# Adaptive norm, folded attention and experts on eight cores: first biases in PSUM, a norm by halves, routing for both halves, turned products first

## The chip, the cores and the metric

The kernel runs on eight cores of one Trainium2 chip, one batch element of 256 tokens and 128 channels on each, with no traffic between cores. The time is the device time of the slowest core in microseconds (us). On a core, TensorE (PE in the profile; its weight loads are PEld) multiplies into PSUM, VectorE (DVE), ScalarE (ACT) and GpSimd (POOL) work elementwise, and SyncE (SP) and ACT issue DMA transfers. Each engine works through its own list in order and waits on semaphores.

## The reference

`mod` is silu(c) @ wmod, in six parts: shift and scale of two norms (sa, ca, sb, cb) and two gates (ga, gb), whose size is at least 0.25.

```python
h = _layernorm(x) * (1 + ca) + sa
x = x + ga * attention(h)      # 12 layers
h = _layernorm(x) * (1 + cb) + sb
x = x + gb * experts(h)
```

The attention of a layer is linear: qkv = x @ Wqkv.T + bqkv, 16 heads of 8 channels, att = q k^T * scale without a softmax, y = att v, x = y @ Wproj.T + bproj + x.

The experts: gate scores are softmax(h @ Wg.T) over 8 experts, the two largest are kept, divided by their sum, and out is the sum over the experts of (a * sigmoid(b)) @ Wo.T + bo, weighted by the kept score, where a and b are the halves of h @ W1[e].T + b1[e].

## The kernel before

**Attention without tokens.** Since there is no softmax, a layer needs of the tokens only 128x128 matrices. w is the normalised x plus one, in two halves of 128 tokens (NT = 2). `gram` (in `gram_bank`) is w^T w, and `ones_g` the column sums of w, the same in each row. From them come u0_t, and from the scale and shift t0_t. Then 12 layers run over matrices: t and u carry the state, k and q come from t, gv and gq from u, m = k^T gv masked by heads, s = m^T q, gs = m^T gq, and s and gs go back into k, gv, t and u of the next layer, through products of the weights made ahead (`weights_ahead`). PSUM keeps sums, and DVE copies them out with the biases added: `copy_k`, `copy_gv`, `copy_t`, `copy_u`. POOL builds the bias tiles ahead of them (`bias_tiles`: gv_bias, gq_bias, u_bias). At the end a (128x130) is applied to the tokens once.

**The front.** SP loads x (L178), then the weights of layer 0 in two parts, layers 1 and 2, the k and v biases of layers 2 and 3 spread over all partitions (`load_biases`, L176), layer 3, more biases, and so on, all in one queue. ACT loads c with two parts of wmod (L604), the columns of biases, and one row with the k and v biases of layers 0 and 1 into the first partition of a cleared tile. DVE takes mean and variance of x, POOL the root (L227), DVE and ACT make the two halves of w (L753, L622). TensorE, after warming products, adds the column sums, `gram` and a product of ones by the row of biases (`rows_bank`), which ACT copies to `bkv_sb` (L625). DVE makes u_shift (L764) and u (L768). TensorE multiplies k, q, gv, gq of layer 0; DVE adds the biases on the way out (L777, L858); the first m product opens the layer loop.

**The middle.** After the loop TensorE multiplies the shift and scale of the second norm (`mod2_bank`), adds x to the token banks by a product with the identity (`residual`), and applies a to both halves, twice each: into `attn_act` for ACT, which squares and sums (L694) and takes the root (L697), and into `attn_dve` for DVE, which copies (L918), inverts the root (L920) and scales an identity by it (L923). One product with this diagonal turns and scales a half (`turned_z`). DVE rounds it to h_hi (L928), ACT writes h_t (L704), DVE the difference h_lo (L933). The copies xc1 also feed x1 on POOL (L313).

**The experts.** Seven experts by two halves are 14 units. A unit is three products of 512 columns (h_hi by the high and the low part of the weights: `hidden_high`; h_lo by the high part: `hidden_low`) onto a bias in one of six PSUM slots. The bias comes by a product (`bias`) or, for units 6, 7, 9, 11 and 13 (`BY_ACT`), by a copy of ACT (L721), both after a gate has freed the slot. ACT takes the sigmoid (L709), DVE gates (L950). The logits of both halves are products of h_t; the routing on DVE finds the two kept experts (L960 to L983) ahead of the first gate. POOL adds the experts (L322). The eighth expert is multiplied the other way round, with its results turned (`turned_part`, `turned_product`). `acc` is turned by TensorE, copied by ACT (L731), multiplied by Wo with the gate (`main_banks`), and DVE puts everything together (L1008, L1021, L1026). SP stores half 0 and ACT half 1.

## Time and profile before

| | us |
|---|---|
| median of 3 runs | 72.01 (71.91 to 72.07) |
| the profiled execution | 71.9 |
| its span, slowest core (4) | 70.1 |
| spans of the eight cores | 69.5 to 70.1 |
| busy: PE | 65.4 (93%) |
| busy: DVE, ACT, POOL | 42.2, 38.5, 42.1 |

The span is the time from the first to the last instruction of a core; the rest of the execution's time lies around it. Busy times are sums over the span, and say nothing of which wait ends last; for that the chain of waits is followed back from the last instruction. The mean granted clock of TensorE on core 4 is 0.997 of full speed. A stretch in the chain that names one engine is a stretch in which each instruction waited only for the one before it on that engine. TensorE's pair of passes for one fp32 product counts as two instructions. Instructions overlap in their engine's pipeline, so that two operations of 0.4 us can take 0.7 together.

### The profile page before, as it was taken

The page shows a single profiled execution, that of the slowest core. Times are in us where ns is not written, and L with a number is a line of the kernel's source. Part 1 is how long each engine was busy: PE and PEld are TensorE (multiplying, and loading weights), DVE is VectorE, ACT ScalarE, POOL GpSimd, SP SyncE. Part 2 cuts the span into 40 slices and gives each one's busy share as a digit, 9 for nine tenths or more (in the row PEclk, how much of TensorE's full clock was granted, in tenths as well). Part 3 has the DMA queues.
Part 4 walks back from the last instruction along what each step waited for, and adds up shares of the span by engine and source line. Part 5 has one row for each costly group of instructions (what it writes and reads, how often), then busy time and mean ns, then how long its engine had stood idle before and what let it go on. Part 6 is the DMA issues. An engine that isn't in the chain of part 4 may idle for free.

```text
span 70.1 us, 1482 instructions; the slowest of 8 cores (69.5 to 70.1 us)
## 1 busy us (share of the span) xinstructions
PE 65.4 (93%) x457; PEld 58.9 (84%) x457; DVE 42.2 (60%) x162; ACT 38.5 (55%) x120; POOL 42.1 (60%) x77
## 2 busy tenths in 40 slices
PE   4996989999999999999999999999999999999950
PEld 4985779999999999999999999889658768889940
DVE  0046185545472828685766858772757999777570
ACT  0654244255344264868685944774982796777400
POOL 6308146057969274999999998398330049995000
PEclk9999999999999999999999999999999999999998
DMA  0889999899999999899730000000000000000002
GB/s 0 178 151 245 255 281 258 234 334 341 375 165 297 299 304 323 270 315 309 276 87 6 0 0 0 0 9 0 0 0 5 0 0 0 0 0 0 9 0 75
DMA packets 5258, 9.46 MB, mean 135 GB/s; under 512 B 1393, under 2 KB 2545, under 8 KB 4994
## 3 DMA queue, kind: packets, MB, share of 16 engines
q1 hardware_dynamic: 4816, 9.15, 46.0%
q10 hardware_dynamic: 434, 0.21, 1.1%
q8 instruction: 4, 0.07, 0.5%
q14 instruction: 4, 0.03, 0.1%
HBM read 9.23 MB, written 0.13 MB: 134 GB/s over the span
## 4 chain that ended last, share of the span: by engine, by line
PE 85%; DMA 5%; DVE 3%; issue 1%; POOL 1%; DVEq 1%; POOLq 0%
PE bank L328 83%; DMA x_sb<-x 5%; PE bank L331 2%; POOL rstd L227 1%; DVE stats L741 1%; DVE u_t L768 1%; DVE u_shift L764 1%; DVEq L45 0%; DVE w L753 0%; DVE base L1021 0%; DVE mean_var L744 0%; DVE var_eps L746 0%; DVE out_sb L1026 0%; DVEq L763 0%; POOLq L230 0%
## 5 line engine op out<-in xcount | busy, mean ns | idle before, releaser
L777 DVE SCALAR_TENSOR_TENSOR k<-bkv_sb,bank 128x128 f32<-128x128 f32 x12 | 3.4, 286 | 10.1 <-PE bank L328 10.1
L254 POOL TENSOR_SCALAR gq_bias<-ones_g,bq_left 128x128 f32<-128x128 f32 x9 | 5.4, 601 | 6.6 <-ACT bq_left_mean L646 6.6
L250 POOL TENSOR_SCALAR gv_bias<-bkv_sb,g_col 128x128 f32<-128x128 f32 x11 | 6.6, 603 | 3.0 <-ACT g_col L630 2.3
L659 ACT ACTIVATE s<-bank 128x128 f32<-128x128 f32 x12 | 3.3, 277 | 9.0 <-PE bank L328 8.9
L257 POOL TENSOR_SCALAR u_bias<-ones_g,beta 128x128 f32<-128x128 f32 x10 | 7.6, 760 | 0.0
L950 DVE SCALAR_TENSOR_TENSOR gm<-bank,kept,sig 128x256 f32<-128x256 f32 x14 | 6.4, 480 | 1.6 <-ACT sig L709 1.5
L328 PE MATMUL bank<-w_sb,tu 128*128 128x128 f32 x44 | 6.9, 275 | 0.0
L328 PE MATMUL bank<-w_sb 128*128 128x256 f32 x22 | 6.6, 381 | 0.0
L328 PE MATMUL bank<-tu,w_sb 128*128 128x128 f32 x42 | 6.5, 275 | 0.0
L709 ACT ACTIVATE sig<-bank 128x256 f32<-128x256 f32 x14 | 5.2, 378 | 2.3 <-PE bank L328 2.3
L328 PEld LDWEIGHTS bank<-w_sb,tu 128*128 128x128 f32 x44 | 6.0, 192 | 0.1
L638 ACT ACTIVATE w_ahead<-bank 128x256 f32<-128x256 f32 x11 | 4.2, 383 | 3.5 <-PE bank L328 3.5
L328 PE MATMUL bank<-w_hi,h_hi 128*128 128x512 f32 x14 | 5.7, 409 | 0.0
L328 PE MATMUL bank<-w_hi,h_lo 128*128 128x512 f32 x14 | 5.6, 402 | 0.0
L322 POOL TENSOR_TENSOR acc<-acc,gm 128x256 f32<-128x256 f32 x8 | 5.6, 733 | 0.0
L328 PEld LDWEIGHTS bank<-tu,w_sb 128*128 128x128 f32 x42 | 5.6, 192 | 0.0
L328 PE MATMUL bank<-gv,k 128*128 128x128 f32 x24 | 5.5, 312 | 0.0
L328 PE MATMUL bank<-w_lo,h_hi 128*128 128x512 f32 x14 | 5.6, 397 | 0.0
L328 PE MATMUL bank<-ones 128*128 128x128 f32 x20 | 4.4, 400 | 1.0 <-POOL ones L213 1.0
L873 DVE TENSOR_TENSOR m<-bank,head_mask 128x128 f32<-128x128 f32 x12 | 3.5, 292 | 2.9 <-PE bank L328 2.9
L284 POOL TENSOR_TENSOR w_lo<-w_sb,w_hi 128x512 fp32r<-128x512 f32 x4 | 5.1, 1270 | 0.0
L651 ACT ACTIVATE w_hi<-w_sb 128x512 fp32r<-128x512 f32 x8 | 5.0, 625 | 0.0
(199 smaller groups left out, 184.4 us busy)
## 6 DMA issues: line engine op xcount, KB each, us to landing
w_sb<-w_layer SPq DMA_DIRECT2D x11, 320.0 KB, 11.1
w_sb<-w_t SPq DMA_DIRECT2D x2, 1024.0 KB, 16.6
bkv_sb<-b_kv SPq DMA_DIRECT2D x2, 512.0 KB, 10.9
b_wide<-b_sel SPq DMA_DIRECT2D x1, 1024.0 KB, 12.8
bkv_sb<-b_kv SPq DMA_DIRECT2D x1, 256.0 KB, 8.4
wmod_sb<-wmod_rest SPq DMA_DIRECT2D x1, 256.0 KB, 18.5
w_sb<-w_layer SPq DMA_DIRECT2D x1, 192.0 KB, 4.6
c_mod_sb<-c_mod ACTq DMA_DIRECT2D x1, 128.5 KB, 3.3
```

What stands on the lines that cost most here:

```text
L250: nc.gpsimd.tensor_scalar(gv_bias[:, layer, :], bkv_sb[:, layer, SECOND], g_col[:], None, ALU.mult).then_inc(S["gv_bias_ready"], 1)
L254: nc.gpsimd.tensor_scalar(gq_bias[:, layer, :], ones_g[:], bq_left[:, layer:layer + 1], None, ALU.mult).then_inc(S["gq_bias_ready"], 1)
L257: nc.gpsimd.tensor_scalar(u_bias[:, layer, :], ones_g[:], beta[:, layer:layer + 1], None, ALU.mult).then_inc(S["u_bias_ready"], 1)
L284: nc.gpsimd.tensor_tensor(w1_lo[:, e, :], w1_sb[:, e, :], f32(w1_hi[:, e, :]), ALU.subtract).then_inc(S["low_by_pool"], 1)
L322: nc.gpsimd.tensor_tensor(acc[:, t], before, gm[:, e, t], ALU.add).then_inc(S["acc_step"], 1)
L328: return nc.tensor.matmul(dst, lhs_t, rhs, start=start, stop=stop, skip_group_check=True)
L638: nc.scalar.activation(w_ahead[:, layer % AHEAD, :], spare_bank[:, BOTH], ACT.Copy).then_inc(S["ahead_ready"], 1)
L651: nc.scalar.activation(w1_hi[:, e, :], w1_sb[:, e, :], ACT.Copy).then_inc(S["w1_rounded"], 1)
L709: nc.scalar.activation(sig[:, n % SLOTS, :], unit_slots[:, n % SLOTS, H:H1], ACT.Sigmoid).then_inc(S["sig_ready"], 1)
L777: nc.vector.scalar_tensor_tensor(out=k[:], in0=bkv_sb[:, layer, FIRST], scalar=1.0 / P, in1=k_bank[:, FIRST], op0=ALU.mult, op1=ALU.add).t ...
L873: nc.vector.tensor_tensor(m[:], m_bank[:, FIRST], head_mask[:], ALU.mult).then_inc(S["m_ready"], 1)
L950: nc.vector.scalar_tensor_tensor(out=gm[:, e, t, :], in0=unit_slots[:, n % SLOTS, 0:H], scalar=kept[:, t, e:e + 1], in1=sig[:, n % SLOTS, ...
```

## The change

- The k and v bias of layer 0 enter PSUM by small products (`plus_inv` by the row, and `ones_g` by the row) onto the products of k and gv, and DVE only copies. The product by 512 columns and ACT's copy of it are gone. Layer 1's biases get a load of their own on SP, spread over all partitions, and layer 3's weights move ahead of the biases of layers 2 and 3. The column sums of both halves come ahead of `gram`.
- x is loaded, and out stored, with two neighbouring tokens in one partition instead of tokens 128 apart.
- The middle norm runs half by half: `attn_act` and `attn_dve` of a half one after the other, squares, root, copy, inverse and diagonal of half 0 and then of half 1. DVE writes h_t itself. POOL makes x1 after h_lo.
- The high products of the second unit are issued ahead of the logits.
- The routing compares both halves in one operation with broadcast operands.
- x1_bo is made between the last gates; the products of the turned expert are all issued ahead of the main ones, and DVE adds them in that order.

Its core, by engine:

```diff
 # SP
-            sp.dma_start(x_sb[:], x.rearrange("(t p) c -> p t c", p=P)).then_inc(S["x_in"], 16)
+            sp.dma_start(x_sb[:], x.rearrange("(p t) c -> p t c", t=NT)).then_inc(S["x_in"], 16)
...
             load_layer(2)
+            load_biases(1, 2, "bkv_first_in")
+            load_layer(3)
             load_biases(2, 4, "bkv_second_in")
-            load_layer(3)
             load_biases(4, 8, "bkv_third_in")
 # POOL
+            nc.gpsimd.memset(plus_inv[:], 1.0 / P).then_inc(S["plus_inv_built"], 1)
...
-            pool.wait_ge(S["bkv_first_ready"], 1)
+            pool.wait_ge(S["bkv_first_in"], 16)
...
-            pool.wait_ge(S["xc1_ready"], NT)
+            pool.wait_ge(S["h_lo_ready"], NT)
             for t in range(NT):
                 nc.gpsimd.tensor_scalar(x1[:, t, :], xc1[:, t, FIRST], xc1[:, t, MEAN_COL:WIDE], None,
 # PE
             mm(ones_g_bank[:, FIRST], ones[:], w[:, 0, FIRST], stop=False)
-            gram(0)
-            pe.wait_ge(S["bkv_rows_in"], 16)
-            mm(rows_bank, ones[:], bkv_rows[:]).then_inc(S["rows_mm"], 1)
             pe.wait_ge(S["w1_ready"], 1)
             mm(ones_g_bank[:, FIRST], ones[:], w[:, 1, FIRST], start=False).then_inc(S["ones_g_mm"], 1)
+            gram(0)
             gram(1).then_inc(S["gram_mm"], 1)
...
-            mm(k_bank[:, FIRST], t0_t[:], w_sb[:, 0, WK]).then_inc(S["k_done"], 1)
+            mm(k_bank[:, FIRST], t0_t[:], w_sb[:, 0, WK], stop=False)
+            pe.wait_ge(S["plus_inv_built"], 1)
+            pe.wait_ge(S["bkv_rows_in"], 16)
+            mm(k_bank[:, FIRST], plus_inv[:], bkv_rows[:, FIRST], start=False).then_inc(S["k_done"], 1)
...
-            mm(gv_bank[:, FIRST], u0_t[:], w_sb[:, 0, WV]).then_inc(S["gv_done"], 1)
+            mm(gv_bank[:, FIRST], u0_t[:], w_sb[:, 0, WV], stop=False)
+            pe.wait_ge(S["ones_g_ready"], 1)
+            mm(gv_bank[:, FIRST], ones_g[:], bkv_rows[:, SECOND], start=False).then_inc(S["gv_done"], 1)
...
-            residual(attn_dve[1], 1)
...
             for t in range(NT):
                 mm(attn_act[t][:, 0:WIDE], w_t[:, tokens(t)], a[:], start=False).then_inc(S["attn_done"], 1)
-            for t in range(NT):
+                if t == 1:
+                    residual(attn_dve[1], 1)
                 mm(attn_dve[t][:, 0:WIDE], w_t[:, tokens(t)], a[:], start=False).then_inc(S["attn_done"], 1)
...
             pe.wait_ge(S["h_hi_ready"], 2)
+            hidden_high(1)
             pe.wait_ge(S["h_ready"], 2)
...
             hidden_low(0)
-            hidden_high(1)
...
-            pe.wait_ge(S["gm_turned_ready"], 1)
-            for t in range(NT):
-                turned_product(0, t)
+            for j in range(NJ):
+                pe.wait_ge(S["gm_turned_ready"], j + 1)
+                for t in range(NT):
+                    last = turned_product(j, t)
+            last.then_inc(S["turned_mm"], 1)
...
-            pe.wait_ge(S["gm_turned_ready"], 2)
-            for t in range(NT):
-                turned_product(1, t).then_inc(S["turned_mm"], 1)
 # ACT
-            act.wait_ge(S["rows_mm"], 1)
-            nc.scalar.activation(bkv_sb[:, 0:2, :], rows_bank.rearrange("p (l c) -> p l c", l=2),
-                                 ACT.Copy).then_inc(S["bkv_first_ready"], 1)
...
-            act.wait_ge(S["squared"], NT)
-            nc.scalar.activation(std2[:], var2[:], ACT.Sqrt).then_inc(S["std2_done"], 1)
+                act.wait_ge(S["squared"], t + 1)
+                nc.scalar.activation(std2[:, t:t + 1], var2[:, t:t + 1], ACT.Sqrt).then_inc(S["std2_done"], 1)
...
-            for t in range(NT):
-                act.wait_ge(S["h_hi_ready"], t + 1)
-                nc.scalar.activation(h_t[:, t * P:(t + 1) * P], turned_z[t], ACT.Identity, bias=mod[:, 0:1],
-                                     scale=one_cb[:]).then_inc(S["h_ready"], 1)
 # DVE
-            dve.wait_ge(S["bkv_first_ready"], 1)
-            copy_k(0)
+            dve.wait_ge(S["k_done"], 1)
+            nc.vector.tensor_copy(k[:], k_bank[:, FIRST]).then_inc(S["k_ready"], 1)
...
+                    if layer == 0:
+                        dve.wait_ge(S["bkv_first_in"], 16)
                     copy_k(layer + 1)
...
+                nc.vector.tensor_scalar(h_t[:, t * P:(t + 1) * P], turned_z[t], one_cb[:], mod[:, 0:1], ALU.mult,
+                                        ALU.add).then_inc(S["h_ready"], 1)
...
+            nc.vector.tensor_tensor(below[:], both_logits, each(largest[:, :, 0:1]),
+                                    ALU.subtract).then_inc(S["below_ready"], 1)
+            noted(nc.vector.tensor_tensor(equal[:], both_logits, each(largest[:, :, 1:2]), ALU.is_equal))
+            noted(nc.vector.tensor_tensor(over[:], both_logits, each(largest[:, :, 1:2]), ALU.is_gt))
...
+            noted(nc.vector.tensor_tensor(equal[:], equal[:], each(rank[:].rearrange("p (o e) -> p o e", o=1)), ALU.mult))
+            after_noted()
+            noted(nc.vector.scalar_tensor_tensor(out=order[:], in0=over[:], scalar=2.0 * E, in1=equal[:], op0=ALU.mult,
+                                                 op1=ALU.add))
...
+            noted(nc.vector.tensor_tensor(kept[:], order[:], each(order_top[:, :, 1:2]), ALU.is_ge))
+            after_noted()
+            noted(nc.vector.tensor_tensor(kept[:], kept[:], score[:], ALU.mult))
...
+                if n >= UNITS - 4 and n % 2 == 0:
+                    t = (n - UNITS + 4) // 2
+                    nc.vector.scalar_tensor_tensor(out=x1_bo[:, t, :], in0=bo_gain[:], scalar=bo_share[:, t:t + 1],
+                                                   in1=x1[:, t, :], op0=ALU.mult, op1=ALU.add).then_inc(S["x1_bo_ready"], 1)
...
+            dve.wait_ge(S["turned_mm"], 1)
+            for t in range(NT):
+                nc.vector.scalar_tensor_tensor(out=base[:, t, :], in0=turned_banks[:, t, FIRST],
+                                               scalar=turned_share[:, t:t + 1], in1=x1_bo[:, t, :], op0=ALU.mult,
+                                               op1=ALU.add).then_inc(S["base_ready"], 1)
```

## Rows read from the trace of the kernel before

**Rows 1.** Spans of the cores: span, mean granted clock of TensorE.

```profile
core 0: 69.5 us, clock 1.000
```

**Rows 2.** The chain of waits in order of time: start, us, what.

```profile
0.79 3.54 DMA x_sb<-x
...
9.36 36.12 PE bank L328 x292
```

**Rows 3.** Timeline of the front: start, us, engine, line, operation, [idle before it, releaser].

```profile
6.26 0.49 ACT L622 ACTIVATE w<-xc,ones,rstd 128x128 f32<-128x128 f32 x1 [0.44 <-POOL rstd L227]
...
6.70 0.46 PE L328 MATMUL bank<-w,ones 128*128 128x128 f32 x2 [0.70 <-DVE w L753]
...
7.22 1.02 PE L328 MATMUL bank<-bkv_rows,ones 128*128 128x512 f32 x2
...
8.08 0.39 PE L328 MATMUL bank<-w,ones 128*128 128x128 f32 x2
...
8.57 0.35 DVE L764 TENSOR_SCALAR u_shift<-bank,shift 128x128 f32<-128x128 f32 x1 [1.62 <-PE bank L328]
...
8.96 0.35 DVE L768 SCALAR_TENSOR_TENSOR u_t<-bank,one_ca,u_shift 128x128 f32<-128x128 f32 x1
...
10.38 0.46 PE L328 MATMUL bank<-gv,k 128*128 128x128 f32 x2
```

**Rows 4.** Timeline of the last products and outputs.

```profile
65.63 0.61 PE L328 MATMUL bank<-wo_gain,gm_turned 128*128 128x128 f32 x4
...
66.07 1.06 PE L328 MATMUL bank<-wo_gain,acc_t 128*128 128x128 f32 x8
...
66.79 0.73 DVE L1021 SCALAR_TENSOR_TENSOR base<-bank,inv,x_bo 128x128 f32<-128x128 f32 x2 [1.06 <-PE bank L328]
...
66.97 0.61 PE L328 MATMUL bank<-wo_gain,gm_turned 128*128 128x128 f32 x4
...
67.46 0.61 DVE L1026 SCALAR_TENSOR_TENSOR out_sb<-bank,turned_share,base 128x128 f32<-128x128 f32 x2
```

**Rows 5.** DMA issues of the page: transfer, queue, size, median us to landing.

```profile
bkv_sb<-b_kv SPq DMA_DIRECT2D x1, 256.0 KB, 8.4
...
c_mod_sb<-c_mod ACTq DMA_DIRECT2D x1, 128.5 KB, 3.3
```

**Rows 6.** The tile of x on core 0, its load's time to landing.

```profile
DMA to landing us min/median/max: 3.0/3.0/3.0
```

**Rows 7.** Timeline: issues on SP, and bias operations of the first layers.

```profile
3.18 0.43 SPq L176 DMA_DIRECT2D bkv_sb<-b_kv  x1
3.66 0.43 SPq L173 DMA_DIRECT2D w_sb<-w_layer  x1
...
11.69 0.61 POOL L250 TENSOR_SCALAR gv_bias<-bkv_sb,g_col 128x128 f32<-128x128 f32 x1 [0.64 <-DMA bkv_sb<-b_kv]
...
13.66 0.29 DVE L799 TENSOR_TENSOR tu<-bank,u_bias 128x128 f32<-128x128 f32 x1
```

**Rows 8.** The tile of the layer weights, the load issued at 3.66.

```profile
DMA to landing us min/median/max: 8.8/8.8/8.8
```

**Rows 9.** Timeline from the middle norm to unit 7.

```profile
51.25 0.73 DVE L928 TENSOR_SCALAR h_hi<-bank,one_cb,mod 128x128 fp32r<-128x128 f32 x2 [0.41 <-PE bank L328]
...
51.76 0.81 ACT L704 ACTIVATE h_t<-bank,mod,one_cb 128x128 f32<-128x128 f32 x2 [0.30 <-DVE h_hi L928]
...
52.66 0.58 PE L328 MATMUL bank<-wg_sb,h_t 128*128 128x8 f32 x4
...
53.28 0.25 DVE L960 MAX8 largest<-bank 128x8 f32<-128x8 f32 x2 [0.33 <-PE bank L328]
...
55.61 2.05 DVE L950 SCALAR_TENSOR_TENSOR gm<-bank,kept,sig 128x256 f32<-128x256 f32 x5
...
57.64 0.19 PEld L328 LDWEIGHTS bank<-w_hi,h_hi 128*128 128x128 f32 x1 [0.26 <-ACT bank L721]
```

**Rows 10.** Timeline of the gates: an operation of DVE on 128x2 elements.

```profile
60.46 0.75 DVE L1000 TENSOR_TENSOR turned_share<-kept,inv 128x2 f32<-128x2 f32 x1
```

More of the change, by code:

```diff
@@ L346, in _ @@
             mm(mod_bank[:, SECOND], wmod_sa, silu_bc[:]).then_inc(S["mod_mm"], 1)
-            keep_warm(k_bank, UNTIL_W)
+            keep_warm(q_bank, UNTIL_W)
             def gram(t):
@@ L400, in _ @@
                 wl = w_sb[:, layer]
-                if layer == 0:
-                    pe.wait_ge(S["ones_g_ready"], 1)
                 pe.wait_ge(S["k_ready"], layer + 1)
@@ L916, in _ @@
             for t in range(NT):
-                dve.wait_ge(S["attn_done"], NT + t + 1)
+                dve.wait_ge(S["attn_done"], 2 * t + 2)
                 nc.vector.tensor_copy(xc1[:, t, :], attn_dve[t][:, 0:WIDE]).then_inc(S["xc1_ready"], 1)
-            dve.wait_ge(S["std2_done"], 1)
-            nc.vector.reciprocal(rstd2[:], std2[:]).then_inc(S["rstd2_done"], 1)
-            dve.wait_ge(S["rstd2_done"], 1)
-            for t in range(NT):
+                dve.wait_ge(S["std2_done"], t + 1)
+                nc.vector.reciprocal(rstd2[:, t:t + 1], std2[:, t:t + 1]).then_inc(S["rstd2_done"], 1)
+                dve.wait_ge(S["rstd2_done"], t + 1)
                 nc.vector.tensor_scalar(rstd_diag[:, t, :], ident[:], rstd2[:, t:t + 1], None,
@@ L955, in logits, with each @@
                 return logit_bank[:, t * E:(t + 1) * E]
+            def each(ap):
+                return ap.broadcast_to([P, NT, E])
+            both_logits = logit_bank.rearrange("p (t e) -> p t e", t=NT)
             dve.wait_ge(S["logit_mm"], 1)
@@ L961, in _ @@
             after_noted()
-            for t in range(NT):
-                nc.vector.tensor_scalar(below[:, t, :], logits(t), largest[:, t, 0:1], None,
-                                        ALU.subtract).then_inc(S["below_ready"], 1)
+            nc.vector.tensor_tensor(below[:], both_logits, each(largest[:, :, 0:1]),
+                                    ALU.subtract).then_inc(S["below_ready"], 1)
+            noted(nc.vector.tensor_tensor(equal[:], both_logits, each(largest[:, :, 1:2]), ALU.is_equal))
+            noted(nc.vector.tensor_tensor(over[:], both_logits, each(largest[:, :, 1:2]), ALU.is_gt))
             dve.wait_ge(S["small_in"], 64)
-            for t in range(NT):
-                noted(nc.vector.tensor_scalar(over[:, t, :], logits(t), largest[:, t, 1:2], 2.0 * E, ALU.is_gt, ALU.mult))
-                noted(nc.vector.scalar_tensor_tensor(out=equal[:, t, :], in0=logits(t), scalar=largest[:, t, 1:2],
-                                                     in1=rank[:], op0=ALU.is_equal, op1=ALU.mult))
             after_noted()
-            noted(nc.vector.tensor_tensor(order[:], over[:], equal[:], ALU.add))
+            noted(nc.vector.tensor_tensor(equal[:], equal[:], each(rank[:].rearrange("p (o e) -> p o e", o=1)), ALU.mult))
+            after_noted()
+            noted(nc.vector.scalar_tensor_tensor(out=order[:], in0=over[:], scalar=2.0 * E, in1=equal[:], op0=ALU.mult,
+                                                 op1=ALU.add))
             dve.wait_ge(S["sig_scores"], 2)
@@ L1001, in _ @@
             gate(SLOTS + 3)
-            for n in range(SLOTS + 4, UNITS):
-                gate(n)
             after_noted()
@@ L1006, in _ @@
             dve.wait_ge(S["x1_ready"], NT)
-            for t in range(NT):
-                nc.vector.scalar_tensor_tensor(out=x1_bo[:, t, :], in0=bo_gain[:], scalar=bo_share[:, t:t + 1],
-                                               in1=x1[:, t, :], op0=ALU.mult, op1=ALU.add).then_inc(S["x1_bo_ready"], 1)
+            for n in range(SLOTS + 4, UNITS):
+                gate(n)
+                if n >= UNITS - 4 and n % 2 == 0:
+                    t = (n - UNITS + 4) // 2
+                    nc.vector.scalar_tensor_tensor(out=x1_bo[:, t, :], in0=bo_gain[:], scalar=bo_share[:, t:t + 1],
+                                                   in1=x1[:, t, :], op0=ALU.mult, op1=ALU.add).then_inc(S["x1_bo_ready"], 1)
             dve.wait_ge(S["b1_cols_in"], 16)
@@ L1018, in _ @@
             dve.wait_ge(S["x1_bo_ready"], NT)
+            dve.wait_ge(S["turned_mm"], 1)
             for t in range(NT):
[L1020 to L1022 removed]
+                nc.vector.scalar_tensor_tensor(out=base[:, t, :], in0=turned_banks[:, t, FIRST],
+                                               scalar=turned_share[:, t:t + 1], in1=x1_bo[:, t, :], op0=ALU.mult,
+                                               op1=ALU.add).then_inc(S["base_ready"], 1)
             for t in range(NT):
                 dve.wait_ge(S["base_ready"], t + 1)
[L1025 to L1028 removed]
+                dve.wait_ge(S["main_mm"], t + 1)
+                nc.vector.scalar_tensor_tensor(out=out_sb[:, t, :], in0=main_banks[:, t, FIRST], scalar=inv[:, t:t + 1],
+                                               in1=base[:, t, :], op0=ALU.mult, op1=ALU.add).then_inc(S["out_ready"], 1)
 def kernel(L0_attn_inputs_embeds, L0_attn_Wqkv, L0_attn_bqkv, L0_attn_Wproj, L0_attn_bproj, L0_ffn_Wg, L0_ffn_W1,
```

39 lines of the change are left out of this document (12 added, 27 removed).

## Prediction

> **What bounds the kernel now.** I read the cores first, then the chain of waits, then the timeline along that chain, and last the DMA views. The cores differ little, but one of them is telling: core 0 takes 69.5 us [rows 1] where the slowest, core 4, takes the page's span of 70.1. The chain of core 4 [rows 2] begins with 3.54 us for the load of x, and from 9.36 us on it is TensorE: one piece of 36.12 us with 292 products, the whole layer loop, with no other engine in it. So nothing that DVE, ACT or POOL do inside the loop is worth time; what counts is when the loop begins, what interrupts TensorE between loop and experts, and the last few instructions. The profiled execution took 71.9 us, 1.8 of it outside the span, and lies 0.1 under the median of 72.01; I sum against 71.9 and add the 0.1 at the end.
>
> In the front [rows 3] TensorE is busy with the wrong thing. The second half of w is ready at 6.75 (6.26 + 0.49, on ACT), but its column sum `ones_g` stands in TensorE's queue behind the 512-wide bias product, and begins at 8.08. The DVE operation that needs it follows 0.49 later, at 8.57, then u at 8.96, then the loop.
>
> **The change part by part.**
>
> *First biases.* The bias product (7.22, two passes of 512 columns) leaves, and the second column sum goes ahead of the first `gram` pair. The pairs at 6.70 and before 7.22 took 0.26 each, so the second sum starts at 6.96, a little after w is there: u_shift at 6.96 + 0.49 = 7.45, 1.12 earlier. u needs the second gram pair too, which starts at 6.96 + 0.52 = 7.48; with the same 0.49 it is there at 7.97, while DVE is free at 7.84. I take 7.9: u comes 1.06 earlier. Given back: the bias of gv is a 128-wide pair of passes in front of the first m product, and eight such passes took 0.90 at the end of the kernel (66.07 to 66.97) [rows 4], so a pair costs 0.22. The bias of k costs the same, but lies in the wait for u (7.7 to 8.3); the row that TensorE now waits for in front of it was there at 7.22, when its product ran. The first m product (10.38) moves by -1.06 + 0.22 = -0.84; the gv pair no longer starts on an empty pipeline, worth up to 0.1. I take -0.95, bounds -0.8 and -1.06. ACT's copy of the bias rows goes as well; it was off the path only because the product was on it. The added fill on POOL and the smaller clearing lie in the 2 us before x arrives.
>
> *Load of x.* One row of 1 KB a partition instead of two of 512 B. The trace has no such load of x; the nearest is c_mod, 1028 B a partition, issued at the same time: 3.3 us to landing [rows 5] against 3.54. That x carries through is seen on core 0: there x landed after 3.0 us [rows 6], 0.5 sooner, and its span is 0.6 shorter. Bounds 0 and -0.5; I take c_mod's, -0.2. The store keeps 512 B rows with a stride; nothing for it, between 0 and +0.1.
>
> *Biases of layer 1 by a DMA of their own, and the load of layer 3 ahead of the second biases.* This adds waits on DVE (in front of the copy of k for layer 1) and POOL. Behind POOL's wait stand the tiles gv_bias and u_bias of layer 1, 0.61 each, and the copies of gv and u wait for them; u's was at 13.66 [rows 7] and comes at about 12.5 now. SP's new issue takes the place of the 256 KB transfer issued at 3.18, which landed 8.4 later [rows 5], at 11.6, when POOL ran on (11.69). Some 1,340 KB had then come in the 9.6 us since the first bytes at about 2.0, 140 KB a us, so half the bytes land 0.9 sooner, at 10.7, and both tiles are done at 12.0: hidden by 0.5. If it landed at 11.6 the tiles would be done at 12.9 and u 0.4 late. The second biases land behind layer 3's load, which landed at 3.66 + 8.8 = 12.5 [rows 7, 8] with the same bytes ahead but for 128 KB: 13.4 now. POOL owes three tiles (1.85) before u of layer 2, due at 13.66 + 3.28 (36.12 over 11 layers) - 1.15 = 15.8, so it may land at 13.95. Hidden by 0.5. Every load after it moves by one issue and 128 KB; the path shows no wait on any. Value 0, bounds 0 and +0.4.
>
> *Middle norm by halves.* Half 0 gets its root and its diagonal early, but TensorE can't use them: the turn product follows four bias products that start after the attention products, now with the residual among them. So h_hi at 51.25 [rows 9] comes 0.15 earlier at best. Then DVE does in series what it shared with ACT: h_hi and h_t of half 0, then of half 1, four operations of 0.37 (0.73 for two): 51.1 + 1.45 = 52.55, as late as ACT's second h_t now (51.76 + 0.81). The high products of the second unit, two of 0.23 and a start of 0.3, now stand ahead of the logits, and can begin when the second h_hi is done at about 52.2: logits at 52.75 instead of 52.66, +0.1. TensorE itself is 0.3 to 0.4 ahead after that, since these products filled its wait.
>
> *Routing for both halves.* From the first MAX8 (53.28) to the first gate (55.61) 15 small operations took 2.33, 0.155 each with their waits. Now there are 13, with two waits more: one subtraction and two comparisons less, a product more, and the masking in two dependent steps. 13 by 0.155 gives -0.3; waits that eat it all give 0. I take -0.25. The first gate comes 0.1 + (-0.25) = 0.15 earlier.
>
> Which of the two counts? Unit 7's weights at 57.64 waited 0.26 for a bias that ACT writes once a gate has freed the slot. So the gates set the time there, TensorE's lead of 0.3 is lost in waiting, and the middle gives -0.15; bounds -0.3 (TensorE's lead, were the gates early enough) and +0.5.
>
> *Last products.* Eight turned passes in a row from 65.63, then eight main ones: the same number, so TensorE ends when it did. Now DVE closes with the main ones [rows 4]. Before, the second `base` could start only after the main pairs (the first at 66.79, the two took 0.73), and both outputs followed it at 67.46, the second 0.3 later at 67.78. Now both bases are done beforehand, and the second output waits only for the last pass: eight passes of 0.113 from 66.53, the last at 67.32, and the 0.35 that lay between such a pass and DVE: 67.67. -0.1, bounds 0 and -0.2. Moving x1_bo between the gates costs nothing as long as DVE waits for sigmoids there; it empties DVE just ahead of the turned products, which must be ready sooner.
>
> Sum: -0.95 - 0.2 - 0.15 - 0.1 = -1.4: 70.5 for the profiled execution, 70.6 against the median.
>
> **A rule that speaks against one edit.** In [rows 10] a DVE product of 128x2 elements took 0.75 us, beside POOL's chain of adds. The Trainium skill, "SBUF — State Buffer", section "Who interferes with whom", says that a DVE instruction with two SBUF inputs can't start beside a GpSimd instruction that reads SBUF; whoever came first holds the port. The row agrees. The change puts POOL's x1 (two operations of 0.6) right behind h_lo, beside the routing, which has four such products. By the rule one of them stalls until x1 is through, which is the first rival below, and gives its 71.1; with products as short as the other routing steps beside an idle POOL the sum stays 70.6.
>
> **The rivals.**
>
> *The middle costs instead of giving.* x1 starts at about 53.0 and ends at 54.2; the first two-input product of the routing is due near 54.1. One stall like that of [rows 10] is up to 0.6; with the logits 0.1 late the gates come 0.4 later than before and the middle is +0.4 instead of -0.15: 71.1. For it speaks that row; against it that x1 is nearly over by then.
>
> *The biases of layer 1 come late.* Landing at 11.6 as the bigger transfer did, u of layer 1 is 0.4 late, and with it every layer: 71.0. For: eight cores load at once. Against: half the bytes at the same place in the queue.
>
> *More.* x lands as on core 0 (-0.5) and the middle gives its 0.3: 70.1.
>
> *Slower.* The second biases are behind 448 KB more than the issue at 3.18 had ahead of it. From 13.95 each us of their landing is a us of the loop; past 15.5 the whole gain is gone, and at 15.8 the time is 72.3. Against it: layer 3's load landed at 12.5, and 2.4 us for 128 KB are needed.
>
> *The change doesn't do what it says.* If another input sets the start of u (the load of layer 0 or c_mod), the front gives nothing: 71.7 or so. Against: w was there 1.3 us before its product.
>
> **How the numbers follow.** Forecast 0.60, more 0.10, middle costs 0.12, late biases 0.09, no front 0.04, slower 0.05. The forecast's own bounds are 70.2 to 71.0; with the more on one side and the two costly cases on the other 8 in 10 lie in 70.0 to 71.4. Within 0.2% is 0.14 us, about what can be told from no change here. Faster: all but the slower case and half of no front, 0.93; within 0.2%: 0.03; slower 0.04.
>
> **What would show it.** Right: no 512-wide product in front, u_shift near 7.3 and the first m near 9.2; the loop's single TensorE piece as long as before (about 36 us, less the front); no POOL or DMA releaser of u; first gate 0.15 earlier relative to the loop's end, unit 6 and 7 still released by ACT's bias; both bases ahead of the last main pass. Wrong: x still landing at 3.5, DVE waiting for bkv in layer 1 or 2, a routing product of 0.5 us or more beside x1, or first outputs no sooner after the last gather.

## The result, and the profile after

| | before | after |
|---|---|---|
| median, us | 72.06 (71.84 to 72.83, 20 runs) | 72.03 (71.14 to 73.91, 20 runs) |
| ratio, 95% interval | | 0.994 (0.9914 to 0.9965) |
| span of the typical core, us | 69.9 to 70.0 | 69.3 |
| span of the slowest core, median of the runs | 70.3 | 70.3 |

The ratio leaves out executions that lie over 1.5% above the fastest of their kernel, eight of the twenty after the change, and in seven of these one core is 1.1 to 3.0 us longer than the middle one, so medians and spans of cores over all executions are given beside it. The typical core is the median of all cores and executions. The forecast was 70.6, in 70.0 to 71.4. A typical core did become 0.65 us faster, half of the 1.4 forecast. The program takes the time of its slowest core, which stood 0.35 over a typical one before and stands 1.0 over it now: by the ratio 0.4 us of the gain is left, by the median of all executions nothing.

The profiled execution of after took 73.0 us. The list of its cores, which answers [rows 1], shows that one core makes it so: span and mean granted clock of each core.

```profile
core 0: 68.8 us, clock 1.000
core 1: 69.7 us, clock 1.000
...
core 4: 68.5 us, clock 1.000
core 5: 71.3 us, clock 1.000
core 6: 68.5 us, clock 1.000
core 7: 69.3 us, clock 1.000
```

Two cores at 68.5 and one at 71.3, all at the full 2.4 GHz. The chain of waits of core 5 names what made the difference (start, us, what; [rows 2] is the chain before):

```profile
3.10 10.25 DMA bkv_sb<-b_kv
...
13.55 0.63 POOL gv_bias L252
14.18 0.03 issue
14.23 0.04 issue
14.27 0.30 DVE gv L775
14.57 0.14 issue
14.71 31.90 PE bank L330 x258
```

TensorE is no longer in the chain from 9.36 on. It is there from 14.71, and ahead of it stand 10.25 us of the new load of layer 1's biases, then the tile gv_bias and the copy of gv that were queued behind it. On core 6 the chain has no such piece, but TensorE alone from the modulation products to the end of the layer loop:

```profile
4.56 39.34 PE bank L330 x316
```

So the wait that the change added decides on one core and is invisible on another.

The front on core 6 answers [rows 3] (timeline: start, us, engine, line, operation, idle before it and releaser):

```profile
5.43 0.49 ACT L622 ACTIVATE w<-xc,ones,rstd 128x128 f32<-128x128 f32 x1
...
5.72 0.75 PE L330 MATMUL bank<-w,ones 128*128 128x128 f32 x4
...
6.58 0.35 DVE L755 TENSOR_SCALAR u_shift<-bank,shift 128x128 f32<-128x128 f32 x1 [0.58 <-PE bank L330]
...
7.03 0.35 DVE L759 SCALAR_TENSOR_TENSOR u_t<-bank,one_ca,u_shift 128x128 f32<-128x128 f32 x1
...
8.65 0.43 PE L330 MATMUL bank<-gv,k 128*128 128x128 f32 x2
```

The 512-wide product is gone, and u_shift starts 1.15 after w's second half where it started 2.31 after. The load of x landed after 2.6 us there ([rows 6]: 3.0 at best before; the tile of x, core 6):

```profile
DMA to landing us min/median/max: 2.6/2.6/2.6
```

The last products and outputs on core 6 answer [rows 4] (timeline, same columns):

```profile
64.11 1.06 PE L330 MATMUL bank<-wo_gain,gm_turned 128*128 128x128 f32 x8
...
65.00 1.06 PE L330 MATMUL bank<-wo_gain,acc_t 128*128 128x128 f32 x8
65.27 0.61 DVE L1017 SCALAR_TENSOR_TENSOR base<-bank,turned_share,x_bo 128x128 f32<-128x128 f32 x2 [1.22 <-PE bank L330]
65.80 0.72 DVE L1023 SCALAR_TENSOR_TENSOR out_sb<-bank,inv,base 128x128 f32<-128x128 f32 x2
```

Both bases are done while the main products run, as forecast; the outputs wait only for these. Start to start, the stretches of the kernels come out as below (us, median of the cores of one profile; worked out from the starts in the traces; "longest" is the worst core; the columns from rows_both on are experiments of the next section).

| stretch | before | after | rows_both | shifted | high_after | together |
|---|---|---|---|---|---|---|
| first work on x | 4.22 | 3.58 | 3.49 | 3.70 | 3.89 | 3.92 |
| x to column sums | 2.34 | 2.34 | 2.34 | 2.48 | 2.57 | 2.34 |
| to u_shift | 1.87 | 0.79 | 1.00 | 0.82 | 0.79 | 0.81 |
| to first m product | 1.81 | 2.08 | 2.08 | 2.08 | 2.08 | 2.08 |
| layer 0 (longest) | 3.44 (3.44) | 3.42 (5.39) | 3.44 (4.19) | 3.41 (5.40) | 3.41 (5.28) | 3.41 (3.41) |
| layer 3 | 3.20 | 3.39 | 3.40 | 3.21 | 3.39 | 3.21 |
| last product of a to attention | 0.97 | 0.83 | 0.83 | 0.83 | 0.83 | 0.83 |
| attention to first MAX8 | 4.62 | 4.86 | 4.87 | 4.87 | 4.74 | 4.73 |
| first MAX8 to first gate | 2.33 | 2.27 | 2.27 | 2.07 | 2.27 | 2.07 |
| first gate to gathering | 9.15 | 9.17 | 9.15 | 9.16 | 9.16 | 9.30 |
| gathering to second output | 2.97 | 2.93 | 2.93 | 2.93 | 2.93 | 2.93 |

Apart from layer 0, cores of one kernel agree within some 0.05 us in every stretch from the loop on, so these rows can be compared between single profiles. Ahead of that the loads, and what waits for them, differ from core to core and from profile to profile: work on x begins 0.64 sooner in the profile of after than in that of before, but 0.30 to 0.33 sooner in high_after and together, with the same load of x.

### The profile page after: what moved, and what is told of

It reads as the page before. It is cut to its first block, busy times and chain, and to the rows that moved or that the text cites. A ratio compares the mean times of both kernels' runs of the same rounds, so it can differ in the third digit from the quotient of the medians.

```text
span 71.3 us, 1485 instructions; the slowest of 8 cores (68.5 to 71.3 us)
## 1 busy us (share of the span) xinstructions
PE 65.7 (92%) x459; PEld 60.2 (84%) x459; DVE 42.9 (60%) x163; ACT 37.2 (52%) x118; POOL 42.1 (59%) x78
## 3 DMA queue, kind: packets, MB, share of 16 engines
HBM read 9.36 MB, written 0.13 MB: 133 GB/s over the span
## 4 chain that ended last, share of the span: by engine, by line
PE 70%; DMA 14%; DVE 5%; SPq 3%; issue 2%; POOL 1%; ACT 1%; DVEq 0%; POOLq 0%; ACTq 0%
PE bank L330 68%; DMA bkv_sb<-b_kv 14%; PE bank L333 2%; SPq L173 1%; DVE out_sb L1023 1%; POOL gv_bias L252 1%; ACT bank L712 1%; DVE gm L941 1%; SPq L180 1%; SPq L179 1%; DVE base L1017 1%; SPq L178 1%; DVE gv L775 0%; DVE largest L955 0%; DVE order_top L973 0%
## 5 line engine op out<-in xcount | busy, mean ns | idle before, releaser
L768 DVE SCALAR_TENSOR_TENSOR k<-bkv_sb,bank 128x128 f32<-128x128 f32 x11 | 3.2, 288 | 11.6 <-PE bank L330 8.9
L330 PEld LDWEIGHTS bank<-ones 128*128 128x128 f32 x20 | 4.5, 331 | 1.0 <-POOL ones L214 1.0
L330 PEld LDWEIGHTS bank<-gv,k 128*128 128x128 f32 x24 | 3.6, 188 | 2.1 <-DVE k L768 1.8
## 6 DMA issues: line engine op xcount, KB each, us to landing
w_sb<-w_layer SPq DMA_DIRECT2D x11, 320.0 KB, 10.6
bkv_sb<-b_kv SPq DMA_DIRECT2D x2, 512.0 KB, 12.5
b_wide<-b_sel SPq DMA_DIRECT2D x1, 1024.0 KB, 11.2
bkv_sb<-b_kv SPq DMA_DIRECT2D x1, 256.0 KB, 11.3
```

The source lines that it names most:

```text
L330: return nc.tensor.matmul(dst, lhs_t, rhs, start=start, stop=stop, skip_group_check=True)
L768: nc.vector.scalar_tensor_tensor(out=k[:], in0=bkv_sb[:, layer, FIRST], scalar=1.0 / P, in1=k_bank[:, FIRST], op0=ALU.mult, op1=ALU.add).t ...
```

## The experiments

Theory at the outset: the front gained what it was to gain, and the load of layer 1's biases, which lost its cover, gives the gain back on the slowest core. Rivals: another transfer or the new layout of x does it; or the later half costs what the front gains.

### Where the late biases sit

**no_wait**: the load stays where it is, but fills a tile that nobody reads; layer 1's k and v biases are left out (zero).

```diff
-            load_biases(1, 2, "bkv_first_in")
+            sp.dma_start(bkv_spare[:], b_kv[1:2].partition_broadcast(P)).then_inc(S["bkv_first_in"], 16)
```

> The changed kernel, with the 128 KB load of layer 1's biases at the same place in SP's queue but into a tile that nobody reads; layer 1's k and v biases are taken as zeros cleared early (those two biases are left out). Same transfers, no wait. Theory A (the slowest core waits for that load, which lands anywhere from 9.2 to 13.4 us): all eight spans within about 0.7 us of each other, none over 69.8, ratio to the kernel before 0.980 to 0.985 (70.6 to 71.0 us). Rival B (the transfers themselves, or the clock, make one core slow, whoever waits): single cores at 70 to 72 us remain, ratio 0.99 to 1.0.

Measured: 71.61 (71.45 to 72.63, 6 runs), 0.9946 (0.9918 to 0.9974); typical core 69.4, slowest 69.8. The ratio is no better than after's, and the theory's 0.980 to 0.985 is missed; the slowest core comes 0.5 down by the medians, which six executions don't separate from after's scatter. The profile says more. The load that nobody reads landed at 12.2 and 12.4 on cores 2 and 4, and layer 0 took 3.41 there as on cores where it came early; where it is waited for, in high_after below, landings at 12.5 and 12.6 go with 4.47 and 5.28. So it is the wait that lengthens layer 0, and not the transfers beside it. These two cores were late none the less (70.9 and 70.7), by the next load. Waits for transfers on core 4 (engine, line and releaser: total, times, longest):

```profile
POOL gv_bias L256 <- DMA bkv_sb<-b_kv: 5.9, 1, 5.9
...
DVE k L771 <- DMA bkv_sb<-b_kv: 1.7, 1, 1.7
```

These are the biases of layers 2 and 3, landed at 15.6, later than the 13.95 that the prediction allowed: its "slower" rival, seen on two of eight cores here. The queue as a whole ran late on these cores, not one load: the unread one ahead of them at 12.2 and 12.4, and the next biases behind them at 17.3, where cores 0 and 5 had 13.9 and 12.8.

**act_queue** and **later_load**: more or less in front of the same load.

```diff
# act_queue: last on ACT's queue
-            load_biases(1, 2, "bkv_first_in")
+            act.dma_start(bkv_sb[:, 1:2, :], b_kv[1:2].partition_broadcast(P)).then_inc(S["bkv_first_in"], 16)
# later_load: one place further back on SP's
-            load_biases(1, 2, "bkv_first_in")
             load_layer(3)
+            load_biases(1, 2, "bkv_first_in")
```

> The changed kernel, with layer 1's biases issued on ACT's queue right behind the bias row, not behind the weights of layers 0 to 2 on SP's. Theory A (late because it is deep in one queue): it lands near 6 us or earlier on every core, nothing waits for it, ratio 0.980 to 0.987; a little of it, up to 0.2 us, may come back through x or c, which it then travels with. Rival B (any such load is late now and then, since eight cores read the same row): POOL and DVE still wait for it on some core, ratio as the changed kernel's, 0.99 to 1.0.

> The changed kernel with layer 1's biases one place further back, behind layer 3's weights (320 KB): the suspected wait doubled. Theory A: every core now waits for it in layer 1, by about 1 us more than before on the typical core (landing near 11.5 to 12 against about 10.3): ratio 1.00 to 1.02, and the profile shows DVE k and POOL gv_bias released by that load on the slowest core. Rival B (its landing does not set the time): no change against the changed kernel, 0.99 to 1.0.

act_queue: 72.89 (72.77 to 74.62, 4 runs), 1.0111 (1.0092 to 1.013). Moving the load didn't free it: for the theory's 6 us it landed at 8.8 to 10.1 on six cores and at 11.6 and 11.7 on two, and on one of these, core 3, layer 1's weights landed at 11.5, so that TensorE itself stood still (it is shown in the last section). later_load: 75.28 (73.81 to 75.89, 4 runs), more than its theory's 2%. There the landing and layer 0 go together core by core in the profiled execution: at 10.9 or earlier 3.41 us, at 11.6 4.06, 12.1 4.46, 12.5 4.81, 13.4 5.05, 14.2 6.03. Past 11 us a microsecond of landing is most of one in the loop, less where the loop itself began late. With no_wait's 3.41 beside it the wait is a cause, with a price and a point from which it counts.

**second_first**: the second biases go ahead of layer 3's weights again. **replicated**: layer 1's biases come from a tensor that holds the row 128 times already, in place of one row read 128 times.

```diff
# second_first
             load_biases(1, 2, "bkv_first_in")
-            load_layer(3)
             load_biases(2, 4, "bkv_second_in")
+            load_layer(3)
# replicated
-            load_biases(1, 2, "bkv_first_in")
+            sp.dma_start(bkv_sb[:, 1, :], b_kv1).then_inc(S["bkv_first_in"], 16)
```

> The changed kernel with the biases of layers 2 and 3 in front of layer 3's weights again, as in the kernel before; layer 1's biases stay where the change put them. Theory A (two waits were uncovered: layer 1's biases on some core of most executions, layer 2's on some core of a few): the executions over 72.3 us with layer 2's biases at 15 to 16 us go, those in which layer 1's biases land after 11 us stay: median 71.7 to 72.0, ratio 0.992 to 0.998. Rival (only the order of layer 3 was wrong): ratio 0.985 or less, no core over 69.9 in span.

> The changed kernel with layer 1's biases loaded from a DRAM tensor that already holds the row 128 times, same bytes, same place in the queue. Theory C (the load is late because 128 packets read the same 1 KB): it lands at 9.2 to 11.4 us on every core, no core stalls for 2.5 us in layer 1, ratio 0.985 to 0.991. Rival A (late because of its place in the queue alone): the same spread as the changed kernel, ratio 0.992 to 0.998, with a core at 12 us or later in the profile or in the spans (70.5 us and more).

second_first: 72.13 (70.94 to 74.21, 12 runs), 0.9915 (0.988 to 0.995); typical 69.3, slowest 70.35: not to be told from after. The second biases now land by 12.4 in its profile; the first still land at 11.3 to 11.7 on three cores, and layer 0 takes up to 3.82. What makes its longest executions, up to 74.21, is in no profile. replicated: 71.83 (71.41 to 72.31, 12 runs), 0.9972 (0.9942 to 1.0003); typical 69.45, slowest 70.05. Neither is this to be told from after. No landing past 11.6 in its profile, but three cores still took 3.73 to 4.25 for layer 0. The form of the transfer is a part of it at most, and eight landings don't show even that.

**rows_both**: the load is taken away. Layer 1's biases come by the row and a product of ones over 256 columns, which takes the place of the two warming products, and ACT copies them; the second biases go back ahead of layer 3.

```diff
-            keep_warm(q_bank, UNTIL_W)
+            pe.wait_ge(S["bkv_rows_in"], 16)
+            mm(wt_bank, ones[:], bkv_rows[:, 2 * P:4 * P]).then_inc(S["rows_mm"], 1)
...
+            act.wait_ge(S["rows_mm"], 1)
+            nc.scalar.activation(bkv_sb[:, 1, :], wt_bank, ACT.Copy).then_inc(S["bkv_first_ready"], 1)
```

> Layer 1's biases come as before by the one row and a product of ones (256 columns, in the place of the two warming products in front of w), and ACT copies them out; their own broadcast load is gone and the second biases stand ahead of layer 3's weights again. Theory (the load that lost its cover takes the gain back on the slowest core): layer 0 takes 3.41 us and layer 1 3.25 on every core, no core stands over 69.9, the typical core is at 69.3 as in the changed kernel and the slowest at 69.7 to 69.8: 71.5 to 71.6 us, 0.993 of before. Rival (anything on SP's queue in these microseconds comes late on one core in eight, the weights as well as the biases): a core still waits 0.5 us or more, now for layer 2's weights or the second biases, and the time is 71.9 to 72.1. Rival (the row lands after 5.4 and the product holds w's sums up): first m product 0.3 us later on all cores, typical core 69.6.

Measured: 71.54 (71.26 to 72.75, 12 runs), 0.9918 (0.9878 to 0.9958); typical core 69.3 as after, slowest 69.75. The theory's medians hold, but its interval and after's overlap, and two of the theory's signs are missed: four of the twelve executions have a core at 70.3 to 70.9, and layer 0 was not 3.41 everywhere (3.64 to 4.19 on three cores). The rival's mechanism is there, at a smaller price. On core 2 TensorE now waits for layer 2's weights, the next load in order of need (waits for transfers on core 2):

```profile
POOL gv_bias L251 <- DMA bkv_sb<-b_kv: 1.6, 1, 1.6
PE bank L329 <- DMA w_sb<-w_layer: 0.5, 1, 0.5
```

On cores 0 and 4 the columns of biases, which stand behind the row on ACT's queue in this kernel, landed at 8.8 and 8.9 and moved the first m product by about 0.7.

### The layout of x

**x_only**: before with the new layout of x and out alone. **old_x**: after with the old one.

```diff
-            sp.dma_start(x_sb[:], x.rearrange("(t p) c -> p t c", p=P)).then_inc(S["x_in"], 16)
+            sp.dma_start(x_sb[:], x.rearrange("(p t) c -> p t c", t=NT)).then_inc(S["x_in"], 16)
```

> The kernel before with x loaded, and out stored, two neighbouring tokens to a partition, and nothing else. Theory: x lands 0.3 to 0.6 us sooner (2.6 to 3.2 us instead of 3.0 to 3.5) and all of it reaches the end: ratio 0.992 to 0.996. Rival: the gain lies in the profiled execution alone or another input then sets the front: ratio 0.998 to 1.002.

> The changed kernel with the old layout of x and out. Theory (x gives nothing, since c and the products in front of the column sums set u's start once x is early): the ratio is that of the changed kernel, 0.992 to 0.998, and u_shift comes within 0.2 us of where it came on the cores of the changed kernel. Rival (x's 0.5 us reach the end in the changed kernel, only not in the old one): slower by 0.3 to 0.5 us, ratio 0.998 to 1.003.

x_only: 72.07 (71.78 to 72.38, 6 runs), 1.0002 (0.9978 to 1.0026). old_x: 72.54 (71.43 to 74.36, 10 runs), 0.9983 (0.9941 to 1.0024). Both say a typical core of 0.2 less with the new layout (69.8 for 70.0; 69.3 for 69.5), the size forecast; in the time of the program neither can be told from nothing. In x_only work on x begins 0.3 sooner, but the column sums follow 2.52 later instead of 2.34: TensorE still has the modulation and warming products in front of them.

### The later half

**late_half**: before with the middle norm, the routing, x1 and the last products of the change.

> The kernel before with the middle norm by halves, the routing for both halves, x1 after h_lo, and the turned products ahead of the main ones; front, loads and x as before. From the changed kernel's core 4 against the kernel before: from the last layer's product to the first gate 7.95 against 7.92 us, from the first gather to the store 3.31 against 3.35. Theory (the later half gives nothing): ratio 0.999 to 1.001. Rival (it gives the 0.25 us that were forecast, hidden in the changed kernel by other waits): ratio 0.996 to 0.997.

Measured: 72.23 (72.03 to 72.68, 12 runs), 1.002 (0.9997 to 1.0044): the later half gains nothing. Its first MAX8 to first gate takes 2.44, more than after's 2.27 with the same operations, which asked for the next two.

**shifted**: after with four more waits on DVE, satisfied long before, so that the rest of its program stands four places further on.

```diff
+            dve.wait_ge(S["ones_built"], 1)   # four times
             dve.wait_ge(S["k_done"], 1)
             nc.vector.tensor_copy(k[:], k_bank[:, FIRST]).then_inc(S["k_ready"], 1)
```

> The changed kernel with four more waits on DVE in front of its first copy of k, all of them satisfied long before; they move every later instruction of DVE's program by four places. Theory (the 0.18 us in which DVE waits for nothing that the profile shows belongs to a place in its program): it moves to an earlier instruction, where DVE waits for TensorE anyway or where it shows elsewhere, and layer 3 takes 3.20 instead of 3.39; of the 2.27 us from the first MAX8 to the first gate some change too. Rival (it belongs to what happens at this time in layer 3, a transfer or POOL's work): layer 3 stays at 3.39 and the idle 0.18 stands in front of the copy of u again.

**high_after**: after with x1 made ahead of h_lo again, and the second unit's high products behind the logits.

```diff
-            pool.wait_ge(S["h_lo_ready"], NT)
+            pool.wait_ge(S["xc1_ready"], NT)
...
-            hidden_high(1)
             pe.wait_ge(S["h_ready"], 2)
...
             hidden_low(0)
+            hidden_high(1)
```

> The changed kernel with two edits undone: POOL makes x1 as soon as xc1 is there, ahead of h_lo, and the high products of the second unit follow the logits. Theory (POOL's x1 beside the routing holds up DVE's products with two operands in SBUF; the products cost the logits their start): from the first MAX8 to the first gate 2.05 us instead of 2.27, with no idle time over 0.12 between the small operations, and from attention to the first MAX8 4.65 to 4.75 instead of 4.87. Rival (the idle time in the routing belongs to a place in DVE's program): 2.27 again. Rival (DVE's four operations in a row set the logits, not TensorE): 4.87 again.

Each has one execution, the profiled one (72.61 and 72.4, with layer 0 at 5.40 on core 6 and at 5.28 on core 3), so only the stretches are read. Timeline of DVE in after, core 4, in layer 3 and in the routing:

```profile
18.27 0.29 DVE L784 TENSOR_TENSOR tu<-bank,beta_mean 128x128 f32<-128x128 f32 x1
18.75 0.29 DVE L790 TENSOR_TENSOR tu<-bank,u_bias 128x128 f32<-128x128 f32 x1 [0.18 <-issue]
...
52.54 0.18 DVE L964 TENSOR_TENSOR equal<-equal,rank 128x16 f32<-128x16 f32 x1
52.94 0.18 DVE L966 SCALAR_TENSOR_TENSOR order<-over,equal 128x16 f32<-128x16 f32 x1 [0.23 <-DVE equal L964]
```

and the same four operations in shifted, core 4:

```profile
18.99 0.29 DVE L784 TENSOR_TENSOR tu<-bank,beta_mean 128x128 f32<-128x128 f32 x1
19.20 0.28 DVE L790 TENSOR_TENSOR tu<-bank,u_bias 128x128 f32<-128x128 f32 x1
...
52.99 0.18 DVE L968 TENSOR_TENSOR equal<-equal,rank 128x16 f32<-128x16 f32 x1
53.20 0.18 DVE L970 SCALAR_TENSOR_TENSOR order<-over,equal 128x16 f32<-128x16 f32 x1
```

The two pauses are gone, 0.18 in layer 3 and 0.20 in the routing, by four waits that were satisfied long before. They belong to places in DVE's program. high_after keeps both. Of its two theories the one on x1 falls: x1 ran from 50.12 to 51.39 there (core 4), clear of the routing, and first MAX8 to first gate stayed at 2.27. The one on the high products holds: attention to MAX8 is 4.74 for 4.86.

### The causes taken away together

**together**: rows_both with the columns of biases ahead of the row again, the four waits of shifted, and the second unit's high products behind the logits.

> The changed kernel with the causes found taken away together: layer 1's biases by the row and the product of ones, as in rows_both but with the columns of biases ahead of the row in ACT's queue; the four waits of shifted on DVE; the high products of the second unit after the logits. Theory (the lost cover of a load, two stalls of 0.18 to 0.2 us at fixed places of DVE's program, and the products in front of the logits are what the change lost): layer 3 at 3.20, first MAX8 to first gate 2.07, attention to first MAX8 4.74, together 0.5 us under rows_both's 71.54; typical core 68.8, slowest 69.2 to 69.4; 71.0 to 71.1 us, 0.985 of before. Rival (time won ahead of a transfer is lost at the next one: with an earlier loop the slowest core waits longer for layer 2's weights, and after the gates for bias copies): 71.4 to 71.5, with layer 0 at 4.0 us or more on several cores or gate to gather above 9.15.

Measured: 71.17 (70.57 to 72.72, 6 runs), 0.9834 (0.9791 to 0.9877): faster than both kernels, with an interval clear of after's (0.9914 to 0.9965). The table names the gains: layer 3 by 0.18, first MAX8 to first gate by 0.20, attention to MAX8 by 0.13, and no late layer 0. Typical core 68.8 as expected, slowest 69.35. Layer 0 is 3.41 on all eight cores of the profile. Two of six executions still had a core at 70.2 and 71.0, so the loads' spread isn't gone. From the first gate to the gathering it takes 9.30 for 9.16: on core 4 TensorE's weight loads wait only 0.05 and 0.09 for ACT's biases there, where they wait 0.60 and 0.26 in after, so that TensorE sets the time itself, which eats 0.14 of what the gates gained.

## Why the prediction was wrong, step by step

**Biases of layer 1: the step that failed on the slowest core.** The text put the landing at 10.7, hidden by 0.5, for a value of 0. As a middle that was good: in five profiles with this load at this place (after, second_first, old_x, shifted, high_after; 40 cores) the median landing is 10.6. But 11 of the 40 landed past 11.2, where the margin ends, 4 of them at 12.5 to 13.4, and the program takes the last of eight. The number of one core in [rows 5, 7] was set against a margin of 0.5, with no spread. The trace of before had one to read: the load at that place of the queue landed from 10.5 to 11.7 over its eight cores, 1.3 apart; POOL waited for it, TensorE did not. That some would land at 13 it did not show, nor do those of x_only and late_half (10.1 to 11.8 on 16 cores), which have before's queue. The rival "biases come late" was the right mechanism, at too low a price (0.4, where core 5 lost 2.0) and too low a chance (0.09). How often it strikes shows in the executions in which one core is over 1 us longer than the middle one: 4 of 73 of before, none of 18 of x_only and late_half, but 20 of 42 of the three kernels with several executions that wait for this load at this place (after, second_first, old_x), and 3 of 12 of replicated. Where it is not waited for, in no_wait, rows_both and together, it is 6 of 24: fewer, but not none, as then the next load in the queue is the late one. By the medians the late cores gave back the 0.65 that a typical core had won; how much of that is this load's and how much that of the loads behind it, the runs don't separate.

**Second biases.** The same error: with 13.4 forecast and 13.95 allowed they landed at 11.4 to 13.3 on seven cores of after, but at 15.3 on the eighth, and at 15.6 and 15.8 on two cores of no_wait.

**First biases: mis-sized.** Forecast -0.95. The working was right to a tenth: 1.08 less to u_shift for 1.12, 0.27 more behind it for the 0.28 that u's 1.06 and the 0.22 of a pair imply. That makes -0.81; the "up to 0.1" for a full pipeline, which the value took in, isn't there. On cores 0, 5 and 7 the modulation and warming products hold the column sums up, 2.60 to 2.76 after the work on x began for 2.34, and -0.68 is the median of the eight. The prediction had no term for these products. Their pace differs from core to core: from 4.63 on core 5 the eight passes mostly start 0.21 us apart and last to 6.50, from 4.56 on core 6 they start 0.11 apart and are through at 5.72, though the granted clock is listed as 1.00 on both.

**Load of x.** Forecast -0.2, and both experiments show 0.2 on a typical core. The way there is partly luck: in x_only x landed 0.3 sooner, and 0.18 of it was lost in front of the column sums.

**Middle: -0.15 forecast, +0.04 measured.** Counted from the last product of a, as the prediction counts, the logits come 0.10 later (0.97 + 4.62 before, 0.83 + 4.86 after), as forecast: the residual's 0.14 only moved from one row of the table to the next, and the high products cost 0.12, by high_after. The term that failed is the routing, -0.06 for -0.25. Its working holds without its pause: 2.07 in shifted is -0.26. So a 0.20 that isn't in any operation took it back.

**Layer 3: no step at all.** 0.19 more on every core, the pause in front of the copy of u; shifted gives 0.18 of it back. The prediction took the loop to be as long as before.

**Last products.** -0.04 for -0.1; within the bounds of 0 and -0.2.

**The rule weighed there.** The routing's product of two operands in SBUF (start 52.54) took 0.18 us beside POOL's x1 (51.60 to 52.80, core 4), and 0.18 in high_after without it. The Trainium skill, "SBUF — State Buffer", section "Who interferes with whom", would have it wait for x1; this trace doesn't show that, and with x1 out of the way, in high_after, the pause stayed. So the 0.75 us of [rows 10] did not measure what x1 does to such a product.

**Sum.** For a typical core -0.68 - 0.2 + 0.19 + 0.04 - 0.04 = -0.69, measured -0.65. Of the 0.7 short of the forecast the first biases are 0.27, layer 3 and the middle 0.19 each, the last products 0.06. For the program the late cores come on top. That a late landing lengthens the loop of its core is shown by later_load and no_wait; why a given core is the late one in an execution, and why the smaller load has the longer tail, is open. On core 5 the transfers moved 81 GB/s from 8 to 11 us where core 4 had 322 (windows of core 5: stretch, length, busy time of each engine, granted clock, DMA share, GB/s):

```profile
8.00:11.00 3.00, 3.00 (x24) 2.83 (x23) 1.84 (x9) 0.97 (x5) 0.00 (x0) 1.00 0.67 81
```

The same window of core 4:

```profile
8.00:11.00 3.00, 3.00 (x24) 2.85 (x23) 1.49 (x6) 1.08 (x4) 1.23 (x2) 1.00 1.01 322
```

## What to carry to other kernels

A load whose margin shrinks has to be judged by the latest of all cores in several executions, not by one landing; where the margin is smaller than the spread of its landings over the cores, its lateness belongs into the forecast as the likeliest case, not among the rivals. Order loads by when they are needed, and where a small product can make the data, let it stand in a gap that TensorE has. If a stretch is some 0.2 us longer than its operations and the trace names no releaser, try moving the program by a few instructions before changing the operations; here that took away both pauses.

## What the runs showed of the hardware

**Pauses at places of a program.** Counted in the trace's list of DVE's instructions, the copy of u in layer 3 is the 60th and `order` in the routing the 188th: 128 apart, in a list that isn't whole (shifted's four waits make it longer by two). In late_half the 188th is the product with rank, and it starts 0.37 later behind the operation before it than in after; its 60th, a wait in front of the copy of u, shows no pause, nor do the two in before. The page of after has the transfers of instructions (queue: packets, MB, share), 8 KB each in the last row:

```profile
q8 instruction: 4, 0.07, 0.3%
q14 instruction: 4, 0.03, 0.2%
```

The Trainium skill, "Vector Engine (DVE) Microarchitecture Reference", section "1.2 Instruction fetch and dispatch (NX sequencer)", has an instruction at 64 bytes, so that 8 KB would be 128 of them by an estimate from it; that fits the distance. That the pauses wait for such a block is not shown, and the times of these transfers speak against it: on core 4 of after they start at 22.9, 27.0, 30.5 and 53.6 us, and the pauses end at 18.75 and 52.94. Of the 16 KB transfers in the row above one is under way at the first pause (17.6 to 18.7), but one is at the same place in shifted too (18.8 to 19.9, the copy of u at 19.20), without a pause. That the pauses go with four added instructions is measured. Why some kernels have one at both places, one at the second only or none is open.

**A late load can cost twice.** In act_queue, core 3, TensorE waited 1.84 us for layer 1's weights (to 11.61). Then its granted clock fell (windows as above; the clock is the third number from the end):

```profile
10.00:11.00 1.00, 0.00 (x0) 0.00 (x0) 0.69 (x3) 0.00 (x0) 0.00 (x0) 1.00 0.91 293
11.00:12.00 1.00, 0.39 (x2) 0.39 (x3) 0.00 (x0) 0.00 (x0) 0.15 (x1) 1.00 1.01 347
12.00:13.00 1.00, 1.00 (x8) 0.97 (x7) 0.00 (x0) 0.41 (x2) 1.00 (x3) 0.68 0.99 378
13.00:14.00 1.00, 1.00 (x4) 0.83 (x4) 0.00 (x0) 0.53 (x2) 0.22 (x3) 0.50 1.08 387
...
15.00:16.00 1.00, 1.00 (x8) 1.00 (x7) 0.62 (x3) 0.00 (x0) 0.00 (x0) 0.61 1.07 326
16.00:17.00 1.00, 1.00 (x12) 1.00 (x11) 0.62 (x3) 0.48 (x4) 0.00 (x0) 1.00 1.12 227
```

From about 12.4 to 15.6 it ran at 0.50, the 1.2 GHz level, and layer 0 took 7.00 us; on core 7, with a landing only 0.4 earlier and the clock at 1.00, 5.36. Two of after's twenty executions, the ones at 73.9, have a core with a mean clock of 0.976 and a span of 72.1 or 72.2: near that of core 3 here (0.977), though no trace of them exists. The same holds for three of later_load's four executions (0.975 to 0.977).
